# A front end that computes thirteen of nineteen maxima units, loads the first group's keys first, and leaves clearing the gaps for later

## The diff under test

Thirteen units of the first group's maxima are computed in the front end; the other six become the first maxima of `attend`. The two halves of the first group's keys are issued on two queues, SyncE's and ScalarE's, and the second group's keys and the remaining rows after them; in the planner's estimates the keys land 6.0 us after their issue, not 2.2 us. GpSimd clears the padding of the value tiles first, then splits the first maxima, and clears the gaps of buffers 2 and 3 after that. Other estimated costs, `HOLD` and nearly all offsets in `SKEW` change too, so the order of the whole front end is laid down anew.

```diff
-FRONT_UNITS = NU
+FRONT_UNITS = 13
...
-HOLD = 0.14
+HOLD = 0.21
...
-SKEW = {"stats0": 1022, "dev0": 884, "xn": 1055, "turn0": -262, "xTh": -1158, "xTl": 804, "f0": -674, "bias": 638,
...
+SKEW = {"stats0": 591, "turn0": -396, "xTh": -2800, "xTl": 167, "f0": -4464, "bias": 1615, "x1": 1308, "stats1": -742,
...
         for b in range(OWN):
-            op("SP", 1000, m(10 + n + 8 * b), ("mst", name, b), ("mlo", name), ("st", name, b))
+            op("SP", 1700, m(10 + n + 8 * b), ("mst", name, b), ("mlo", name), ("st", name, b), *([("keys", 0, 1)] if b else []))
+    stored = [("st", name, q) for name in "qk" for q in FIRST_BATCH] + [("mst", "q", 0), ("mst", "k", 0)]
     for t in range(EARLY):
         for e in range(2):
-            op(LOADER[t], 3300, 700 + 2 * t + e, ("keys", e, t), *[("st", name, q) for name in "qk" for q in FIRST_BATCH], ("mst", "q", 0), ("mst", "k", 0), tail=2200)
-            op(LOADER[t], 900, 710 + 2 * t + e, ("rests", e, t), *[("st", name, q) for name in "qk" for q in FIRST_BATCH], ("mst", "q", 0), ("mst", "k", 0), tail=2200)
+            op(LOADER[e], 3300, 700 + 2 * t + e, ("keys", e, t), *stored, *(("keys", e, u) for u in range(t)), tail=6000)
+            op(LOADER[e], 900, 710 + 2 * t + e, ("rests", e, t), *stored, *(("keys", e, u) for u in range(EARLY)), tail=2200)
...
                 if t == 0 and r == 0:
-                    pe.wait_ge(s_gap, 2 * (BUFS - EARLY) + 1)
+                    pe.wait_ge(s_pad, BUFS)
...
-            for n in range(EARLY, BUFS):
+            for n in range(BUFS):
+                pool.memset(v[n][:, QT * GH * VW:VPAD], 0.0).then_inc(s_pad, 1)
+
+            def gaps(n):
                 for at, op in enumerate((q[n], k[n])):
                     pool.memset(op[HALF // 2:HALF, :, :].bitcast(FP32), 0.0).then_inc(s_gap, 1)
                     pool.wait_ge(s_gap, 2 * (n - EARLY) + at + 1)
-            for n in range(BUFS):
-                filled = pool.memset(v[n][:, QT * GH * VW:VPAD], 0.0)
-            filled.then_inc(s_gap, 1)
...
                 elif what == "split":
                     split(t)
+                    if t == 0:
+                        pool.wait_ge(s_mp, SPLITS)
+                        for n in range(EARLY, BUFS):
+                            gaps(n)
```

More of the change, by code:

```diff
@@ new lines @@
+SKEW = {"stats0": 591, "turn0": -396, "xTh": -2800, "xTl": 167, "f0": -4464, "bias": 1615, "x1": 1308, "stats1": -742,
+        "x1n": 1288, "turn1": -63, "x1h": -4366, "x1T": -2836, "gap": 2449, "vt": 1236, "lat": -317, "latp": -1161,
+        "vst": 2179, "root": -752, "const": -398, "x1st": 1751, "sqr": 1518, "kv": 124, "gate": 1185, "marks": -242,
+        "again": 1531, "relu": 2642, "mix": -423, "var": -1176, "re": 264, "ksl": -329, "x": 48, "mid": -1583,
+        "st": 2525, "vb": 1405, "mixh": 887, "mrows": -2005, "rests": -966, "k": -213, "q": -881, "kk": -1864,
+        "whi": 412, "r": 123, "hi": -2692, "sqf": -3020, "more": 2559, "lo": -169, "brows": -1686, "wsum": 1139,
+        "wcen": -2010, "sub2": -706, "sub1": -1257, "x1l": -851, "keys": 1691, "qbd": -2588, "pbd": 367, "mxp": -995,
+        "mxr": 1345, "dev1": -808, "lora": 254, "dif": -1347, "wlo": -1464, "sq": 257, "small": 2, "mixl": -643,
+        "pvp": 178, "cen": -596, "qkp": -888, "ffn": -101, "fst": -318, "pick": -851, "xn": 389, "v": -101,
+        "dev0": 471, "mst": -364}
@@ L400, in latent @@
         src = ("cur", n, 0) if it == 0 else ("lat", n, it - 1)
-        op("PE", 870 if w == W else 330, r, ("latp", n, it), src, ("bd", 0), ("cen", 1, it),
+        op("PE", 950 if w == W else 330, r, ("latp", n, it), src, ("bd", 0), ("cen", 1, it),
            *([("norm", 1, 0)] if n == 1 and it == 0 else [("eps", 1, it)] + last_of(("lat", 1, it)) * (n == 2) if it > 0 else []))
@@ L418, in through @@
             for half in range(last + 1):
-                op("PE", 880 if full else 280, r + half, (kind + "p", it, half), *needs)
+                op("PE", (880 if kind == "qk" else 1150) if full else 280, r + half, (kind + "p", it, half), *needs)
             op("DVE", dve(512 if full else 128), r, (kind + "c", it, 0), (kind + "p", it, 0), *last_of(("scp", it, 0) if kind == "pv" else ("op", it - 1, 0)))
@@ L459, in front_steps @@
     op("POOL", 770, m(4), ("mrstd",), ("mstat",))
-    op("DVE", 400, m(5), ("mx1n",), ("mrstd",))
+    op("DVE", 800, m(5), ("mx1n",), ("mrstd",))
     op("PE", 200, m(6), ("mturn",), ("mx1n",))
@@ L465, in front_steps @@
     for n, name in enumerate("qk"):
-        op("PE", 800, m(10 + n), ("mp", name), ("mlow",), *weights)
+        op("PE", 1000, m(10 + n), ("mp", name), ("mlow",), *weights)
         op("ACT", 250, m(10 + n), ("mhi", name), ("mp", name))
-        op("DVE", 250, m(10 + n), ("mre", name), ("mhi", name))
+        op("DVE", 390, m(10 + n), ("mre", name), ("mhi", name))
         op("ACT", 250, m(10 + n), ("mmid", name), ("mre", name))
@@ L471, in front_steps @@
         for b in range(OWN):
-            op("SP", 1000, m(10 + n + 8 * b), ("mst", name, b), ("mlo", name), ("st", name, b))
+            op("SP", 1700, m(10 + n + 8 * b), ("mst", name, b), ("mlo", name), ("st", name, b), *([("keys", 0, 1)] if b else []))
+    stored = [("st", name, q) for name in "qk" for q in FIRST_BATCH] + [("mst", "q", 0), ("mst", "k", 0)]
     for t in range(EARLY):
         for e in range(2):
-            op(LOADER[t], 3300, 700 + 2 * t + e, ("keys", e, t), *[("st", name, q) for name in "qk" for q in FIRST_BATCH], ("mst", "q", 0), ("mst", "k", 0), tail=2200)
-            op(LOADER[t], 900, 710 + 2 * t + e, ("rests", e, t), *[("st", name, q) for name in "qk" for q in FIRST_BATCH], ("mst", "q", 0), ("mst", "k", 0), tail=2200)
+            op(LOADER[e], 3300, 700 + 2 * t + e, ("keys", e, t), *stored, *(("keys", e, u) for u in range(t)), tail=6000)
+            op(LOADER[e], 900, 710 + 2 * t + e, ("rests", e, t), *stored, *(("keys", e, u) for u in range(EARLY)), tail=2200)
         op("SP", 2800, 200, ("const", t), ("marks",), ("gap", 2 * t), ("gap", 2 * t + 1))
     op("SP", 1400, 205, ("const", 2), ("marks",))
-    op("PE", 800, m(20), ("mp", "v"), ("mlow",), ("mx1",))
+    op("PE", 1000, m(20), ("mp", "v"), ("mlow",), ("mx1",))
     op("DVE", 350, m(20), ("mvb",), ("mp", "v"))
-    op("DVE", 600, m(20), ("mmix",), ("mdif",))
+    op("DVE", 780, m(20), ("mmix",), ("mdif",))
     op("ACT", 400, m(20), ("mmixh",), ("mmix",))
     op("DVE", 300, m(20), ("mmixl",), ("mmixh",))
-    op("PE", 800, m(20), ("mp", "kk"), ("mmixl",))
-    op("PE", 800, m(20), ("mp", "r"), ("mmixl",), ("mre", "q"))
+    op("PE", 1000, m(20), ("mp", "kk"), ("mmixl",))
+    op("PE", 1000, m(20), ("mp", "r"), ("mmixl",), ("mre", "q"))
     op("ACT", 200, m(20), ("mrelu",), ("mp", "kk"))
@@ L489, in front_steps @@
     op("DVE", 200, m(20), ("mksl",), ("msqf",))
-    op("PE", 800, m(20), ("mp", "kv"), ("mksl",), ("mvb",))
+    op("PE", 1000, m(20), ("mp", "kv"), ("mksl",), ("mvb",))
     op("ACT", 300, m(20), ("mgate",), ("mp", "r"))
@@ L2034, in attend @@
         s_ow = sem("t_ow_parts")
-        s_gap = sem("t_gap_zero")
+        s_gap, s_pad = sem("t_gap_zero"), sem("t_pad_zero")
         s_const = [scr["t_s_const0"], sem("t_const_in")]
```

## The computation

```python
def _L0_attn_ref(x, ...):              # 16 heads of 16, three rounds on the first 16 rows of each batch
    ...
    for it in range(MAX_ITER):
        ql = qcur[:, :, :E] @ Wlq.T + blq
        ...
        ai = jnp.einsum('bhqk,bhkd->bhqd', jax.nn.softmax(logits, axis=-1), vl)
        ...
    return out @ Wo.T + bo

def _L1_attn_ref(x, q_w, q_b, kv_w, kv_b, o_w, o_b):
    q = (x @ q_w + q_b).reshape(Bx, Tx, NH, HD).transpose(0, 2, 1, 3)
    kv = (x @ kv_w + kv_b).reshape(Bx, Tx, 2, NH, HD).transpose(2, 0, 3, 1, 4)
    k, v = (kv[0], kv[1])
    att = jnp.einsum('bhqd,bhkd->bhqk', q, k) * (1.0 / np.sqrt(HD))
    att = att + build_alibi_bias(NH, Tx)[None]
    causal = jnp.tril(jnp.ones((Tx, Tx), dtype=bool))
    att = jnp.where(causal[None, None], att, -jnp.inf)
    att = jax.nn.softmax(att, axis=-1)
    y = jnp.einsum('bhqk,bhkd->bhqd', att, v)
    return y.transpose(0, 2, 1, 3).reshape(Bx, Tx, Cx) @ o_w + o_b

xn = _layernorm(x, axis=-1)            # x: 16 x 1024 x 256
x = x + _L0_attn_ref(xn, ...) + _L0_ffn_ref(xn, ...)
xn = _layernorm(x, axis=-1)
x = x + _L1_attn_ref(xn, ...) + _L1_ffn_ref(xn, ...)
```

## The kernel as it stood

| | before |
|---|---|
| time, median of 3 runs | 465.29 us (465.09 to 466.88) |
| the profiled execution | 463.79 us |
| its span, slowest core (core 3) | 462.0 us (cores: 452.3 to 462.0) |
| matrix engine (PE) busy | 406.2 us (88%) |
| VectorE (DVE) busy | 340.2 us (74%) |
| ScalarE (ACT) busy | 272.7 us (59%) |
| GpSimd (POOL) busy | 171.9 us (37%) |
| mean granted matrix-engine clock, core 3 | 0.929 |

### Profiler output for the unedited kernel

One profiled execution on the slowest core, in us unless ns is written; L12 is line 12 of the kernel. 1 busy time (PEld: TensorE's weight loads), 2 busy tenths in 40 slices (PEclk: granted clock), 3 DMA queues, 4 the chain that ended last, 5 costly groups with the idle time before them and its releaser, 6 DMA issues.

```text
span 462.0 us, 9731 instructions; the slowest of 8 cores (452.3 to 462.0 us)
## 1 busy us (share of the span) xinstructions
PE 406.2 (88%) x3765; PEld 260.5 (56%) x3765; DVE 340.2 (74%) x641; ACT 272.7 (59%) x590; POOL 171.9 (37%) x295
## 2 busy tenths in 40 slices
PE   9798788959799972997496998999999999999895
PEld 9577667849799962786232443444343434363253
DVE  2377799998989731898386699998989999950313
ACT  1052657775687750374066377786868768758860
POOL 7050124423553540342720222692334131413770
PEclk9779999988899995599579799999999999999999
DMA  7801012413433699034138676251506000016011
GB/s 151 234 13 24 14 35 73 138 35 105 138 98 93 155 167 245 6 113 139 50 79 157 160 148 199 61 106 42 126 5 150 17 1 4 1 50 229 0 47 46
DMA packets 50318, 42.19 MB, mean 91 GB/s; under 512 B 10118, under 2 KB 42880, under 8 KB 50272
## 3 DMA queue, kind: packets, MB, share of 16 engines
q1 hardware_dynamic: 48420, 39.78, 33.5%
q10 hardware_dynamic: 1852, 1.80, 2.2%
HBM read 26.08 MB, written 15.01 MB: 89 GB/s over the span
## 4 chain that ended last, share of the span: by engine, by line
PE 37%; SPq 3%; DVE 3%; ACT 2%; POOL 2%; DMA 2%; issue 1%; ACTq 1%; POOLq 0%
PE t_y L2212 13%; PE t_r L2196 13%; PE t_a L188 6%; PE t_a L2176 3%; ACT t_prob L2259 2%; DVE t_mxc L212 2%; DMA t_k<-in_k_one 1%; SPq L118 1%; PE t_a L193 1%; PE t_r L2221 1%; POOL t_k L2374 1%; POOL t_q L2374 1%; ACTq L2278 1%; SPq L98 1%; DMA t_q<-t_mrows 0%
## 5 line engine op out<-in xcount | busy, mean ns | idle before, releaser
L2259 ACT ACTIVATE t_prob<-t_r 128x512 f32<-128x512 f32 (+2 forms) x320 | 152.0, 561 | 59.7 <-PE t_r L2196 59.2
L212 DVE TENSOR_REDUCE t_mxc<-t_a 128x2 f32<-128x1024 f32 (+3 forms) x133 | 149.0, 1158 | 25.7 <-PE t_a L193 23.1
L2196 PE MATMUL t_r<-t_q,t_k 122*128 122x128 bf16 (+1 forms) x576 | 90.8, 280 | 3.2 <-ACT t_prob L2259 2.6
L2212 PE MATMUL t_y<-t_prob,t_v 128*32 128x512 f32 (+3 forms) x768 | 77.9, 499 | 0.6 <-POOL t_prob L2396 0.5
L2396 POOL TENSOR_SCALAR_AFFINE_SELECT t_prob<-t_prob 128x512 f32<-128x512 f32 x64 | 40.2, 634 | 96.5 <-ACT t_prob L2259 96.5
L2196 PEld LDWEIGHTS t_r<-t_q,t_k 122*128 122x128 bf16 (+1 forms) x576 | 38.8, 99 | 54.2 <-ACT t_prob L2259 33.7
L188 PE MATMUL t_a<-t_k,t_q 51*128 51x128 bf16 (+3 forms) x504 | 51.9, 286 | 9.0 <-DMA t_k<-in_k_one 4.4
L188 PEld LDWEIGHTS t_a<-t_k,t_q 51*128 51x128 bf16 x504 | 19.7, 99 | 54.2 <-issue 28.1
L212 DVE TENSOR_REDUCE t_mxc<-f_c 128x2 f32<-128x1024 f32 (+3 forms) x19 | 21.5, 1163 | 14.6 <-PE f_c L193 14.3
L2212 PEld LDWEIGHTS t_y<-t_prob,t_v 128*32 128x32 f32 x768 | 17.6, 109 | 20.9 <-issue 12.5
L1675 POOL TENSOR_TENSOR f_mixs<-f_mix,f_mixs 128x512 fp32r<-128x512 f32 x16 | 21.0, 1321 | 20.8 <-ACT f_mixs L1210 17.3
(11 more groups left out here) (293 smaller groups left out, 839.8 us busy)
## 6 DMA issues: line engine op xcount, KB each, us to landing
scr_q<-f_part SPq DMA_DIRECT2D x16, 192.0 KB, 2.5
scr_k<-f_part SPq DMA_DIRECT2D x16, 192.0 KB, 2.6
t_q<-scr_q SPq DMA_DIRECT2D x14, 192.0 KB, 4.3
t_k<-scr_k SPq DMA_DIRECT2D x14, 192.0 KB, 4.8
t_q<-scr_q SPq DMA_DIRECT2D x42, 64.0 KB
t_k<-scr_k SPq DMA_DIRECT2D x42, 64.0 KB
scr_values<-f_v SPq DMA_DIRECT2D x8, 272.0 KB, 2.8
t_v<-scr_values SPq DMA_DIRECT2D x8, 272.0 KB, 5.3
```

The source lines that it names most:

```text
L212: return V.tensor_reduce(out, data, AX.X, ALU.max, negate=True)
L2196: mm = pe.matmul(ring[n % RING_BANKS][:, at * w + lo:at * w + hi], k[z][0:depth, head, j * P:(j + 1) * P], q[z][0:depth, head, q0 + lo:q0 ...
L2212: mm = pe.matmul(ybank[32 * h:32 * h + 32, q0 - 512 * c:q0 - 512 * c + w], v[t % BUFS][:, (j * GH + h) * VW:(j * GH + h) * VW + 32], prob[ ...
L2259: nc.scalar.activation(prob[:, at % SLOTS, h0:h0 + m, 0:w], ring[n % RING_BANKS][:, 0:m * w].rearrange("p (h n) -> p h n", h=m), ACT.Exp). ...
```

## Timing with the edit

Faster: a run takes 4.6% less time than it did.

The changed kernel took 444.49 us, the median of 4 runs, beside 465.19 us for the kernel before: a ratio of 0.954 (95% interval 0.949 to 0.960). A later set of 6 runs on the chip gave 0.957 (0.952 to 0.962). So 20 us or a little more are gone, 4.3 to 4.6% of the time. The profiled execution has a span of 443.2 us on its slowest core (core 2; the eight cores lie between 435.6 and 443.2 us), the matrix engine is busy for 405.1 us of it (before: 406.2), and its mean granted clock on that core is 0.957 (before: 0.929). Executions in which the cores of one die ran at a lower clock are left out of every time and ratio in this text; among the runs of the changed kernel and its variants that is one, of the four with the old loads.

What follows compares the result with a forecast made beforehand. The prediction took the matrix engine to be held by the keys' landing and then to limit the stretch after the stall; 9 + 3 + 3 - 2 = 13 us less gave 452 us, range 444 to 462 us.

Steps and rivals of the forecast that it cites:

- The stall: Matrix engine waiting 12.1 us for the first group's keys until 182.0 us; about 3 us remain, 9 us less.
- The clock behind the stall: Granted clock 0.50 from 180 to 190 us; a short stall leaves most of the full clock in place, 3 us less.
- The six units: Moved from front end to attention's start: 7.3 us of VectorE freed, but the matrix engine limits the stretch; 3 us less.
- The clearing: GpSimd's gap clearing before the first split, 219.6 to 227.0 us; the six units need as long, maxima come no sooner.
- the masks: At the attention's start: clearing moved to just ahead of the first masks may lose 1 to 2 us; 2 us in the sum.
- The newly laid order of the front end: Rival: keys issued later or engines held in earlier steps, stall stays 12 us, about 468 us; chance of slower 0.07.

## Review

### Why the prediction was right about the stall and too small in the sum

The main cause of the measured outcome is double. About half of the 20 us is the landing of the first group's keys: with the new order of the loads put alone into the old kernel the stall of 10 us ahead of the first unit of maxima was gone on all eight cores and the time fell by 9.2 us (ratio 0.980), and with the old order of the loads put back into the changed kernel a stall of 7.0 to 10.7 us came back and cost 10 to 11 us. About the other half is the order of the whole front end, which was laid down anew: with the new order of the loads in both, the kernel with the old order of the front end stands at 0.980 of the kernel before and the one with the new order at 0.960, 9.4 us apart. The change at the start of the attention, thirteen units and late clearing together, is worth 1 to 3 us at most.

**The stall.** The prediction took 9 us off by letting 3 of the 12.1 us remain. Nothing remained, on any core; the stall was 10.3 us on the median core and 12.1 us only on one of the slowest, which the page shows. The mechanism held: the matrix engine reached the first unit at 169.9 us before and at 169.5 us after, so the keys' landing alone had held it. Before, SyncE and ScalarE issued the remaining rows of both groups, 1.5 MB, ahead of the keys, and the second group's keys beside the first group's. All DMA engines were taken up from 160 to 180 us (shares 1.05 and 1.07), and the first group's keys were in 14.1 us after the last of their loads had been issued (167.9 to 182.0 us). In the changed kernel they were in 3.7 us after it (162.8 to 166.5 us), 3.0 us ahead of the unit. The Trainium skill, "DMA: Bandwidth & Descriptors", section "Issuing engines are not separate DMA queues", says that transfers started by different engines run on the same 16 DMA engines and interleave, so that issuing on several saves only the time of issue. The trace of the kernel before agrees: the second group's keys on ScalarE's queue, issued about 3 us after the first group's on SyncE's, were all in at 181.1 us, the first group's at 182.0 us. Holding the second group back was not needed: with the new order of the loads alone in the old kernel its keys were issued directly behind the first group's, and these were in 4.2 us after their last issue (median of the cores; 11.5 us before). How much of the delay was due to the rows ahead, to the second group's keys beside and to the single queue, no run separates.

**The clock behind the stall** was priced at 3 us, on the ground that with a short stall most of the full clock would stay. In the old order it did not, though the stall was gone: from the first unit to the attention its mean was 0.89 before and 0.90 with the stall taken away by the loads alone, and the stretch took 36.9 and 36.6 us (medians of the cores). In the new order it did: with the old loads put back, and the stall with them, the mean was 0.92 and the stretch took 28.6 us, without the stall 1.00 and 26.5 us. So the clock was worth 2.1 us in the kernel as changed, and nothing without the new order.

**The six units** were to free 3 us in the front end and to cost nothing later. They free 5.4 us there (31.9 against 26.5 us from the first unit to the attention), because VectorE and not the matrix engine sets the pace of this stretch: with nineteen units it is busy for 30.7 of the 31.9 us, the matrix engine for 26.8. The prediction had it the other way round. But at the start of the attention the split then waits 9.8 us for them. With all nineteen units in the front end and the clearing late, the time was 439.68 us, 0.949 of the kernel before, against 0.954 and 0.957 with thirteen, and the first logits came 6.9 us after the start of the attention against 15.5 us (14.3 us in a second profile). Moving the units gave no gain, and may have cost some; the intervals overlap.

**The clearing** was said to spend the time that the six units now spend, and that held: with thirteen units, clearing early or late made 0.958 and 0.957 of the kernel before. That the masks would lose 1 to 2 us by it did not hold; the first mask waits for ScalarE, 0.7 us after the clearing has ended.

**The step that failed** is one that the sum did not have. The newly laid order of the front end stood in the prediction only as a risk ("the newly laid order issues the keys later or holds other engines in the earlier steps"), with a price of zero in the likeliest case. It was worth 9.4 us, nearly as much as the loads: up to the attention, on the slowest cores, the matrix engine idled 23.0 instead of 27.5 us and spent 10.1 instead of 14.8 us on warm products, matmuls laid into gaps that compute nothing. What in the new order does this stays open. The terms that the sum did have came to 13 us and measured 10 to 14: 9 to 11 for the loads with the clock, 1 to 3 at most for the start of the attention. So these terms together were about right, in part by luck, since 3 us for the six units were not there and the 2 us for the masks were not lost; and still the time came out at the lower edge of the range (444 us), in the second set below it. The rows that would have priced the order stood in the profile: the idle time and the warm products of the matrix engine before 170 us are what such an order can give back.

### What to carry to other kernels

Where a change lays an order down anew, give the new order a price of its own: the idle time of the engine that sets the pace, and its filler work, up to the stage's end, bound what it can give as long as that engine's own work stays the same (here 151.6 and 151.7 us of it in the two orders), and the stall that the page shows is only a part of that. A transfer that is waited for should be issued ahead of what is not yet wanted, on every queue: with 1.5 MB of other rows ahead the keys landed 11.5 us after their last issue, with these behind 4.2 us (medians), though other loads followed at once. And of two pieces of work that are moved into the same wait, only the longer counts: here late clearing was worth 5 us with all units done in time and nothing with six units standing in its place.

### What was not expected of the hardware

Taking away a stall of 10 us ahead of a stretch did not raise the clock of the stretch. With the new order of the loads alone in the old kernel, the mean granted clock from the first unit to the attention was 0.90, and 0.89 before (medians of the cores). Before, part of the time at the lower level (1.2 GHz) fell into the stall itself: on core 1 the matrix engine stood still from 167.7 to 178.0 us, and the clock was low from 171.3 to 181.5 us. Without the stall the clock still fell on six of the eight cores, after the first units, between which the matrix engine idled for less than 1 us at a time: on the slowest core from 177.4 to 184.2 us, after gaps of 0.6 and 0.5 us. On the two cores where it stayed up the stretch took 34.8 us, on the five with a mean of 0.89 to 0.90 it took 36.6 to 36.9 us. These two had such gaps too, so what made the difference stays open.

VectorE's reductions of the maxima took as long beside GpSimd's clearing, to within 0.01 us. VectorE's timeline of the kernel with thirteen units and early clearing has one of them while GpSimd clears (195.3 to 202.6 us):

```profile
197.03 1.22 DVE L212 TENSOR_REDUCE t_mxc<-t_a 128x2 f32<-128x1024 f32 x1
...
205.11 1.22 DVE L212 TENSOR_REDUCE t_mxc<-t_a 128x4 f32<-128x1024 f32 x1
```

The second row is one with the clearing done: 1.22 us in both. The Trainium skill, "GPSIMD Engine Reference", section "1. Specifications", states contention for the interface that the two engines share for VectorE's instructions in a two-port mode or with two inputs in SBUF. These reductions have one input, in PSUM, and the trace agrees.
